# Six instead of seven fetched groups, a smaller exact top-16 search, and a reordered end of the expert stage

## The diff under test

Three things change.

- The group of the last head that was fetched becomes dense: 18 sections of 16 steps, and 6 fetched groups of 43 blocks.
- The search for the 16 best pairs takes the 8 instead of the 16 best keys of each half. Its row has 158 instead of 54 sums: every key of the first half with the best of the second (64), every key of the second half but its 8 best with the best of the first (64 places), and 30 inner pairs of ranks 1 to 8. In a dense section the 6 match_replace and 6 second max over 64 keys go, and 3 match_replace are new. In a fetched group the row number of a border pair is worked out by arithmetic and the one-hot work covers 30 instead of 54 candidates, tile by tile. The parts of a fetched group are placed by a table of sizes that also counts the pieces of the same step.
- In `front` the key, value and query products of the first two chunks are issued before the expert stage is through, in banks that are free by then; rounding of hidden tiles goes to VectorE only in the first 16 of 48 units; the residual additions of VectorE move behind the head norms; and the numbers of filler products change (14 to 24, 6 to 4).

```diff
...
-CAND = [(0, 1, 16), (1, 1, 8), (2, 2, 5), (4, 4, 3), (8, 8, 1)]
-NCAND = sum(n * m for _, n, m in CAND)
+BEST = 8
+INNER = [(0, 2, 7), (2, 2, 4), (4, 4, 2)]
+NINNER = sum(n * m for _, n, m in INNER)
+NROW = 2 * NK + NINNER
 
...
-    c["number"] = np.tile(np.arange(NCAND, dtype=np.float16)[:, None], (P, 1, TOPK))
+    c["number"] = np.tile(np.arange(2 * NK, NROW, dtype=np.float16)[:, None], (P, 1, TOPK))
...
+        FIRST_HEADS_AT = UNITS + 4
 
         def by_vector(k):
-            return k % 3 == 2
+            return k % 3 == 2 and k < NE
...
-        AFTER_TOKENS, AFTER_RETENTION, BEFORE_GATES, AFTER_EXPERTS, BEFORE_LAST_HEADS, AFTER_PROJ = 22, 20, 12, 14, 6, 16
+        AFTER_TOKENS, AFTER_RETENTION, BEFORE_GATES, AFTER_EXPERTS, BEFORE_LAST_HEADS, AFTER_PROJ = 22, 20, 12, 24, 4, 16
...
+        kv3 = [psA[0:P, 0, 0:3 * 2 * D], psB[0:P, 1, 0:3 * 2 * D], psB[0:P, 2, 0:3 * 2 * D]]
+        q3 = [psA[0:D, 1, 0:C3], psB[0:D, 0, 0:C3], psA[0:D, 1, 0:C3]]
...
+            def heads_in(u):
+
+                need_xT(NORM3, u)
+                for ti in range(3):
+                    mm = pe.matmul(kv3[u][:, ti * 2 * D:(ti + 1) * 2 * D], xT1[:, u, cols_of(ti)], wkv3[:, :], start=True, stop=True)
+                mm.then_inc(s_kv3_ps, 1)
+                if u == NU - 1:
+                    pe.wait_ge(s_q3, 1)
+                pe.matmul(q3[u], wq3[:, :], xT[:, u, :], start=True, stop=True).then_inc(s_q3_ps, 1)
...
+                if n == FIRST_HEADS_AT:
+                    pe.wait_ge(s_hid, UNITS)
+                    heads_in(0)
+            pe.wait_ge(s_gated, UNITS)
+            heads_in(1)
             turn_y(NU - 1)
             fill(AFTER_EXPERTS)
-
-            for u in range(NU):
-                if u not in TURN_NORMED.values():
-                    pe.wait_ge(s_hid, UNITS)
-                    turn_normed(NORM3, None, psA, (u,))
...
+            turn_normed(NORM3, None, psA[:, 2:3, :], (NU - 1,))
+            heads_in(NU - 1)
...
             squares(1)
-            head_root(8, 0)
-            root(9, st[:, 0, last], st[:, 1, last])
-            head_root(10, 1)
-            copy_normed(NORM3, xT, psA, (2,))
-            squares(2)
-            head_root(11, 2)
+            head_root(7, 0)
+            root(8, st[:, 0, last], st[:, 1, last])
+            head_root(9, 1)
+            root(10, st[:, 0, last], st[:, 1, last])
+            copy_normed(NORM3, xT, psA[:, 2:3, :], (NU - 1,))
+            squares(NU - 1)
+            head_root(11, NU - 1)
...
+            head_sums(0)
             last_norm(NU - 1, "stats")
             last_norm(NU - 1, "spread")
-            head_sums(0)
+            head_sums(1)
             last_norm(NU - 1, "norm")
             last_norm(NU - 1, "layer")
             last_norm(NU - 1, "stats2")
             last_norm(NU - 1, "spread2")
-            head_sums(1)
             last_norm(NU - 1, "norm2")
             for u in range(NU - 1):
-                head_norm(u, (8, 10)[u]).then_inc(s_kvm, 1)
+                head_norm(u).then_inc(s_kvm, 1)
             head_sums(NU - 1)
-            for u in range(NU):
-                residual(u)
-            c(head_norm(NU - 1, 11))
+            c(head_norm(NU - 1))
             last = kv[:, 3 * NU - 3:, :]
             c(v.tensor_tensor(last, last, hln_w[:, :].unsqueeze(1).to_broadcast([P, 3, 2 * D]), ALU.mult))
             v.tensor_tensor(last, last, hln_b[:, :].unsqueeze(1).to_broadcast([P, 3, 2 * D]), ALU.add).then_inc(s_kvn_v, 1)
+            residual(0)
             dve.wait_ge(s_kvs_ps, 1)
             v.tensor_tensor(kvs[:, :], psC[0:D, 0, 0:D], headmean[:, :], ALU.mult).then_inc(s_kvs, 1)
+            residual(1)
             for u in range(NU):
                 dve.wait_ge(s_out3, u + 1)
                 v.tensor_tensor(xT[:, u, :], xT[:, u, :], psB[0:D, u, 0:C3], ALU.add).then_inc(s_ret3, 1)
+            residual(NU - 1)
...
-FETCHED_HEADS, LAST_FETCHED = 2, 1
-FETCHED = [(h, c) for h in range(FETCHED_HEADS) for c in range(NU)] + [(H - 1, c) for c in range(NU - LAST_FETCHED, NU)]
-DENSE = [(h, c) for h in range(FETCHED_HEADS, H) for c in range(NU) if (h, c) not in FETCHED]
-SECTIONS, H_DENSE, ROW_HEADS = len(DENSE), H - FETCHED_HEADS, FETCHED_HEADS + 1
+FETCHED_HEADS = 2
+FETCHED = [(h, c) for h in range(FETCHED_HEADS) for c in range(NU)]
+DENSE = [(h, c) for h in range(FETCHED_HEADS, H) for c in range(NU)]
+SECTIONS, H_DENSE, ROW_HEADS = len(DENSE), H - FETCHED_HEADS, FETCHED_HEADS
 NP = KT // 2
 
-PIECES = {0: ("max0",), 1: ("max1",), 2: ("drop0",), 3: ("drop1",), 4: ("next0",), 5: ("next1",), 6: ("shift",), 7: ("sums",),
+PIECES = {0: ("max0",), 2: ("max1",), 5: ("shift",), 6: ("drop",), 7: ("inner",),
           8: ("smax",), 9: ("sdrop",), 10: ("snext",), 11: ("bound",), 12: ("parts",), 14: ("scale",), 15: ("low",)}
 
-SECOND_PIECES = {0: ('shift', 'sums'), 1: ('smax', 'sdrop', 'snext'), 2: ('bound', 'parts'), 3: ('scale',), 4: ('low',)}
+SECOND_PIECES = {0: ('shift', 'drop', 'inner'), 1: ('smax', 'sdrop', 'snext'), 2: ('bound', 'parts'), 3: ('scale',), 4: ('low',)}
...
-FETCH_PARTS = [(what, half) for what in ("max", "drop", "next", "where", "where_next") for half in range(2)]
-FETCH_PARTS += [(what, 0) for what in ("sums", "best", "best_where", "best_drop", "best_next", "best_where_next", "rows", "less_best")]
-FETCH_PARTS += [(what, ti) for ti in range(3) for what in ("match", "hit", "pick")] + [("weigh", 0), ("spread", 0)]
+FETCH_PARTS = [(what, half) for what in ("max", "where") for half in range(2)]
+FETCH_PARTS += [(what, 0) for what in ("drop", "keys", "row", "inner", "best", "best_where", "best_drop", "best_next", "best_where_next", "less_best")]
+FETCH_PARTS += [(what, ti) for what in ("match", "hit") for ti in range(3)] + [("half", 0)] + [("inner_key", ti) for ti in range(3)]
+FETCH_PARTS += [(what, 0) for what in ("first", "second", "outer_key", "weigh", "spread")]
+
+PIECE_SIZE = {"max0": 6, "max1": 6, "shift": 8, "drop": 9, "inner": 5, "smax": 7, "sdrop": 10, "snext": 7, "bound": 4, "parts": 8, "scale": 5, "low": 6}
+PART_SIZE = {"max": 6, "where": 9, "drop": 9, "keys": 4, "row": 7, "inner": 9, "best": 7, "best_where": 11, "best_drop": 10, "best_next": 7,
+             "best_where_next": 11, "less_best": 4, "match": 3, "hit": 5, "half": 5, "inner_key": 5, "first": 5, "second": 6, "outer_key": 5, "weigh": 4,
+             "spread": 11}
+UNIT_SIZE = 11
...
-        for k, part in enumerate(FETCH_PARTS):
-            at = first + k * (end - first) // len(FETCH_PARTS)
+
+        room = [max(1, UNIT_SIZE - sum(PIECE_SIZE[what] for what in PIECES.get(m % NP, ())) if g else 1) for m in range(first, end)]
+        room_to = list(itertools.accumulate(room))
+        sizes = [PART_SIZE[what] for what, _ in FETCH_PARTS]
+        for part, before in zip(FETCH_PARTS, itertools.accumulate([0] + sizes)):
+            at = first + next(n for n, r in enumerate(room_to) if r * sum(sizes) > before * room_to[-1])
...
-            def best_keys(s, what, rows):
...
+                    ch.send(v.max(t8[:, ti, w, :], sc[:, 3 * c + ti, w, h, :]))
+
+            def inner_pairs(chain, to, of):
+
+                o = 0
+                for a, na, nb in INNER:
+                    dst = to[:, :, o:o + na * nb].rearrange("p t (a b) -> p t a b", a=na)
+                    chain.send(v.tensor_tensor(dst, of[:, :, 0, a:a + na].unsqueeze(3).to_broadcast([P, 3, na, nb]),
+                                               of[:, :, 1, 1:1 + nb].unsqueeze(2).to_broadcast([P, 3, na, nb]), ALU.add))
+                    o += na * nb
 
...
+                if what[:-1] == "max":
+                    best_keys(s, rows[3 * int(what[-1]):][:3])
                 elif what == "shift":
 
...
-                    for w in range(2):
-                        top = t16[:, :, w, 0:1]
-                        ch.send(v.tensor_tensor(tr[:, :, w, :], t16[:, :, w, :], top.to_broadcast([P, 3, TOPK]), ALU.subtract))
-                        ch.send(v.tensor_tensor(ab[:, w, :, :], sc[:, 3 * c:3 * c + 3, w, h, :], top.to_broadcast([P, 3, NK]), ALU.subtract))
-                elif what == "sums":
-                    o = 0
-                    for a, na, nb in CAND:
-                        dst = cand[:, :, o:o + na * nb].rearrange("p t (a b) -> p t a b", a=na)
-                        ch.send(v.tensor_tensor(dst, tr[:, :, 0, a:a + na].unsqueeze(3).to_broadcast([P, 3, na, nb]),
-                                                tr[:, :, 1, 0:nb].unsqueeze(2).to_broadcast([P, 3, na, nb]), ALU.add))
-                        o += na * nb
+                    ch.send(v.tensor_tensor(tr[:, :, :, :], t8[:, :, :, :], t8[:, :, :, 0:1].to_broadcast([P, 3, 2, BEST]), ALU.subtract))
+                    for w, to in ((0, row[:, :, 0:NK]), (1, ab[:, 1, :, :])):
+                        ch.send(v.tensor_tensor(to, sc[:, 3 * c:3 * c + 3, w, h, :], t8[:, :, w, 0:1].to_broadcast([P, 3, NK]), ALU.subtract))
+                elif what == "drop":
+                    for ti in range(3):
```

(137 more changed lines are left out.)

28 lines of the change are left out of this document (5 added, 23 removed).

## The program it belongs to

```
h = concat(cls_tok, patch_embedding(x))                  # 1025 tokens x 64 for each batch element
h = h + retention(layernorm(h))
h = h + moe(layernorm(h))                                # 16 experts, top 2
h = h + linear_attention(layernorm(h))                   # 16 heads of 4, k and v normed in each head
h = h + pk_attention(layernorm(h))                       # the part below, 8 heads

def _pk(x):                                              # P = 2, NUM_KEYS = 64
    sim = einsum('pbnhd,pkhd->pbnhk', q, pk_keys)
    scores, idx = top_k(sim, 16)
    index = idx[0][..., :, None] + 64 * idx[1][..., None, :]
    score = scores[0][..., :, None] + scores[1][..., None, :]
    final_scores, pk_idx = top_k(score, 16)              # 16 of 256 pairs
    return softmax(final_scores), take_along_axis(index, pk_idx)

k = einsum('bnhk,bnhkd->bnhd', kv_scores, keys_table[ind])
v = einsum('bnhk,bnhkd->bnhd', kv_scores, values_table[ind])
out = causal_softmax_attention(q, k, v) @ Wo
```

## Where the time went without the edit

| what | value |
| --- | --- |
| time, median of 3 runs (lowest, highest) | 982.96 us (981.11, 991.93) |
| profiled execution: its time, span of its slowest core | 974.16 us, 972.4 us |
| spans of the 8 cores | 931.7 to 972.4 us |
| mean granted TensorE clock of the cores | 0.955 to 0.967 |
| busy in the span: TensorE, weight load, VectorE, ScalarE, GpSimd | 842.1, 602.9, 740.2, 513.5, 407.8 us |
| first and last table product of the 17 sections | 191.8 and 772.8 us |

### Profiler output for the unedited kernel

One profiled execution on the slowest core, in us unless ns is written; L12 is line 12 of the kernel. 1 busy time (PEld: TensorE's weight loads), 2 busy tenths in 40 slices (PEclk: granted clock), 3 DMA queues, 4 the chain that ended last, 5 costly groups with the idle time before them and its releaser, 6 DMA issues. The chain is left out here.

```text
span 972.4 us, 15367 instructions; the slowest of 8 cores (931.7 to 972.4 us)
## 1 busy us (share of the span) xinstructions
PE 842.1 (87%) x4649; PEld 602.9 (62%) x4649; DVE 740.2 (76%) x2694; ACT 513.5 (53%) x1277; POOL 407.8 (42%) x443
## 2 busy tenths in 40 slices
PE   6699867787878799989999899999998868888886
PEld 3468734554555566656666566666766557777776
DVE  1667867699997797987998799896744358877885
ACT  1328623654534355645545455545654467777775
POOL 7417721000464565665665565565663011111110
PEclk9789997899999899998999999999998979999999
DMA  9600000002112211131113111311111000000000
GB/s 209 182 1 2 1 1 0 1 1 88 33 44 98 66 39 42 43 126 33 42 41 130 38 39 42 125 44 36 44 44 28 1 13 2 1 1 1 1 1 12
DMA packets 14772, 41.25 MB, mean 42 GB/s; under 512 B 7180, under 2 KB 7342, under 8 KB 13796
## 3 DMA queue, kind: packets, MB, share of 16 engines
q0 software_dynamic: 11168, 22.35, 9.0%
q1 hardware_dynamic: 3524, 17.93, 5.9%
HBM read 39.99 MB, written 0.26 MB: 41 GB/s over the span
## 5 line engine op out<-in xcount | busy, mean ns | idle before, releaser
L1095 POOL DMA_INDIRECT memory_sb_fetched<-in_rows_dram,memory_sb_f_index x301 | 294.6, 979 | 301.4 <-PE memory_psKV L1189 116.3
L1215 PE MATMUL memory_psKV<-memory_sb_ww,kept_sb_table 128*128 128x342 f32 x1088 | 419.7, 476 | 0.0
L1554 DVE SCALAR_TENSOR_TENSOR memory_sb_ww<-memory_psS,memory_sb_ww 128x684 f32<-128x684 f32 x272 | 234.0, 861 | 72.6 <-ACT memory_sb_ww L1326 64.6
L1326 ACT ACTIVATE memory_sb_ww<-memory_psS 128x684 f32<-128x684 f32 x272 | 201.5, 749 | 157.5 <-PE memory_psS L1149 111.1
L1215 PEld LDWEIGHTS memory_psKV<-memory_sb_ww,kept_sb_table 128*128 128x128 f32 x1088 | 180.7, 194 | 19.8
L1149 PE MATMUL memory_psS<-memory_sb_stack,kept_sb_sel 128*128 128x342 f16 x544 | 125.9, 314 | 25.3 <-DVE memory_sb_ww L1554 23.0
L1189 PEld LDWEIGHTS memory_psKV<-memory_sb_f_w,memory_sb_fetched 128*128 128x128 f32 x602 | 107.3, 194 | 49.5 <-issue 3.2
L1149 PEld LDWEIGHTS memory_psS<-memory_sb_stack,kept_sb_sel 128*128 128x128 f16 x544 | 48.0, 100 | 91.8 <-DVE memory_sb_ww L1554 42.5
L1849 DVE TENSOR_TENSOR attn_sb_ex_lo<-attn_psB,attn_sb_ex_hi 114x342 fp32r<-114x342 f32 x144 | 63.3, 452 | 26.7 <-ACT attn_sb_ex_hi L1828 24.4
L1189 PE MATMUL memory_psKV<-memory_sb_f_w,memory_sb_fetched 128*128 128x8 f32 x602 | 83.4, 225 | 0.0
L1828 ACT CAST attn_sb_ex_hi<-attn_psB 114x342 fp32r<-114x342 f32 x144 | 58.1, 408 | 45.0 <-PE attn_psB L1769 43.7
(11 more groups left out here) (326 smaller groups left out, 1443.3 us busy)
## 6 DMA issues: line engine op xcount, KB each, us to landing
kept_sb_table<-in_table_dram SPq DMA_DIRECT2D x6, 2048.0 KB
memory_sb_fetched<-in_rows_dram,memory_sb_f_index POOLq DMA_INDIRECT x301
front_sb_xt<-in_x_dram SPq DMA_DIRECT2D x4, 544.0 KB, 13.6
kept_sb_table<-in_w_dram SPq DMA_DIRECT2D x2, 512.0 KB, 18.2
front_sb_wsp<-in_L_tok_W_dram SPq DMA_DIRECT2D x1, 630.0 KB
front_sb_hid_apart<-in_w_dram POOLq DMA_DIRECT2D x1, 512.0 KB, 14.6
kept_sb_table<-in_wq_dram SPq DMA_DIRECT2D x2, 256.0 KB, 22.9
kept_sb_pkeys<-in_pkeys_dram POOLq DMA_DIRECT2D x1, 512.0 KB, 21.2
```

What stands on the lines that cost most here:

```text
L1095: v.indirect_dma_start(fetched[:, n % RING, :], None, t["rows"], bass.IndirectOffsetOnAxis(f_index[:, g % 2, b:b + 1], 0)).then_inc(s_fetc ...
L1215: mm = pe.matmul(psKV[:, 0:C3], tab[:, h % 2, kt, :], ww[:, m % WW, k, :], start=False, stop=(kt == KT - 1))
L1326: act.activation(ww[:, m % WW, :, :], bank(m), ACT.Exp).then_inc(s_exp, 1)
L1554: v.scalar_tensor_tensor(ww[:, m % WW, :, :], bank(m), -SHIFT, ww[:, m % WW, :, :], ALU.is_ge, ALU.mult).then_inc(s_weight, 1)
```

## On the chip

The edit saved 4.8% of the run time.

The change takes the kernel from 982.04 us to 939.33 us (medians of 4 runs; 935.29 to 940.96 us after). The ratio on record is 0.952, with a 95% interval of 0.941 to 0.962; the two medians by themselves give 0.957. The forecast was 966 us, in a range of 952 to 983 us. In some executions of these kernels the cores of one die show a lower granted clock and the time is some per cent longer, so the times and the spans of the longer die in the experiments are medians of the other executions.

The account below looks back on a forecast made before the run. The prediction took VectorE to bound the lookup's first stretch and TensorE the stretches where VectorE is relieved. Its terms, +11 - 15 - 10 - 4 = -18 us, gave 965 us; it predicted 966 us, range 952 to 983 us.

Parts of the forecast that it names:

- The step that failed: In the lookup, ScalarE's 19.3 us of remote waits were counted as stalls the added dense section shares, within its +11 us.
- the new section: Lookup, TensorE: 16 more steps at 1.40 us add 22 us, 43 fewer blocks return 15; with turn and stalls +11 us.
- TensorE's 15 us: Lookup: 43 fewer fetched blocks, each loading two weight tiles at 0.36 us, give TensorE back 15 us.
- VectorE's relief: Lookup: less VectorE work saves 15 us in the VectorE-bound first part and 10 us later, half of TensorE's waits for weights.
- The front: Ahead of the lookup: three residual additions and idle time leave the path, saving 4 us.
- The strongest case against: TensorE already paces the whole lookup; the added section costs 16 x 1.76 us less 15, plus stalls: 988 us; no own chance.
- 1.40 us for a step without one: Lookup, TensorE's pace: 1.85 us a step with blocks at 0.36 us each, so about 1.40 us for a step without a block.

## Afterwards

### Why the prediction was wrong

**The main cause.** Some three quarters of the gain come from stalls of ScalarE on one die of the chip that grow with the gathers, and the forecast had no such term. In a stall ScalarE stands still though its input lies ready, and the other engines come to wait for it; the four cores of the other die, called quiet here, have none. Beside the experiments the slowest core of the kernel before took 972.7 us, 38 us over the cores of its quiet die (median 934.9 us); after the change it took 939.3 us, 13 us over them (926.3 us). So 25 of 33 us lie in that distance; with the 982.0 us measured beside the change it would be 34 of 43 us. Two runs show that the gathers do it. With 43 gathers added to the changed kernel whose rows nobody reads, 301 in all as before, it took 975.5 us, while the quiet die stayed at 926.0 us. The changed kernel with a seventh fetched group, and 301 gathers, took 962.0 us; with all the work of that group on VectorE and TensorE, but 45 gathers left out, it took 936.5 us, while the quiet die stayed at 912.9 us. ScalarE's waits with a remote releaser, which no engine of its own core is seen to end, were 32 to 91 us a core on the stalled die with 301 gathers (three kernels) and 4 to 29 us with 256 or 258 (five kernels). What on the chip, or in the recording of the profile, turns gathers into stalls stays open.

**The step that failed** is the one that counted ScalarE's 19.3 us of remote waits in 340 us as a share that each step carries, and so as a cost of the new section. They belong to the gathers and to one die only. The hint was in the numbers before: of cores with the same program and the same amount of work, core 0 took 936.5 us at a granted clock of 0.961 and core 5 took 969.0 us at 0.962. The profile was read on the slowest core alone, and its pace from stretches of 37 us with 20 steps, beside which that core has others with 16. One look at core 0, where no such wait occurs, would have split the 581 us of the lookup into 539 us of work and some 40 us of stalls. Making the group dense was then priced only for its work, and the 43 gathers that go with it were priced as TensorE's 15 us.

**The new section: right, where nothing stalls.** Forecast was +11 us for 16 more steps and 43 fewer blocks. On the quiet die it cost 10.8 us with the old search (934.9 to 945.7 us) and 13.6 us with the new one (912.7 to 926.3 us). On the metric the same edit brings 14 us (972.7 to 958.4 us) and 23 us (962.0 to 939.3 us): the sign turns.

**VectorE's relief: right at the start of the lookup, too large later.** The forecast was 25 us, 15 at the start of the lookup and 10 later. With the front left as before and six fetched groups, the new search with its placement brought 12.8 us on the quiet die (945.7 to 932.9 us) and 14.2 us on the metric (958.4 to 944.1 us). The start came nearly as forecast: on quiet cores the first 64 steps took 141 us before and 127.5 us after. Later a step went from 1.91 to 1.88 us by the search and its placement with seven groups in both kernels, and from 1.85 to 1.83 us with six: 6 and 4 us in all, where 10 were forecast. Over the whole lookup a quiet core took 539 us for 272 steps before (core 0) and 539 us for 288 after (core 4), 1.98 and 1.87 us a step. TensorE's waits for the weights at its weight loads fell from 43.5 to 17.4 us on those cores, more than forecast, and the later steps didn't get shorter by as much; what held them instead is not shown.

**The front: right.** Forecast 4 us; 4.8 us on the metric, 6.6 us on the quiet die.

**The strongest case against** was that TensorE sets the pace everywhere, which would have given 988 us. It counted 16 x 1.76 us for the new section, a fetched block in each step, though the section brings no blocks; at the prediction's own 1.40 us for a step without one it is 6 us less. The part of it that was true, a section dearer than a fetched group, is what the quiet die shows; the sum there came to -8.6 us where -18 us were forecast. The rest of the gain was nowhere in the list of rivals.

**The placement by sizes** is worth little: with the parts of five groups spread evenly again the kernel took 943.7 us, 4.4 us more, and 2.3 us more on the quiet die.

### What to carry to other kernels

When the metric is the slowest of several cores that run the same program, compare a fast core with a slow one before pricing a change: what differs between them is no work of the kernel, and it can be the larger term. Price a gather not only by its issue and by its use but by what it does to the other engines; here 43 unused ones cost 36 us on the slowest core and nothing on the cores of the quiet die. And where two ways to do the same work differ in gathers, measure both numbers of them, since the cheaper one on a quiet core (seven fetched groups, 912.7 us) was the dearer one on the chip (962.0 us).

### What the hardware showed that was not expected

- The stalls don't grow in proportion: 258 gathers over the same stretch give 10 to 21 us of them a core with the new search, 301 give 38 to 91 us. They were short in all five kernels with 256 or 258 gathers and long in all three with 301. The traces speak for the rate and against the total number: after, 15 of the 17 waits on cores 0 to 3 end before 345 us and the other two at 444 and 448 us, though the gathers go on to about 700 us. In the two stretches of 37 us from 265 us, 23 or 24 gathers begin on each of these cores, and 18 to 22 in each full one after them; before, the stalled cores had 20 to 25 in all of them, and stalls to the end. In the three other kernels with 258 gathers (the old search with six groups, the change without its front, and the change with evenly placed parts) 54 of 61 waits end before 345 us; with seven groups of which 45 gathers are left out, a few go on to 503 us. No run changed the rate alone, or the bytes.
- They come on one die only, either one, and only between the first and the last gather: on core 4 before, the first ends at 250.1 us and the last at 734.4 us, and the gathers go from 241.3 to 746.2 us. Attention, 200 us without gathers, has none.
- ScalarE is the engine that stops most, in pieces of up to 6.6 us before (8.9 us with the new search and seven groups). GpSimd and VectorE have such waits too, GpSimd 6 to 15 us a core before, on the same die only. The cause on the chip stays open.
- The traces of these cores have gaps of their own: the line for the six table loads gives a median of 8.2 us to landing on core 0 before and none on core 4, as below. The gaps are widest where the stalls are. After, from 250 to 350 us, where most stalls lie, the trace of stalled core 3 holds 330 records of landings and that of quiet core 4 holds 1010; from 350 to 700 us, with few stalls, 2118 and 3029. So recording and stalling may have to do with each other, and all times here come from executions with recorded spans: whether a kernel would stall without any recording is not shown.

```profile
...
kept_sb_table<-in_table_dram SPq DMA_DIRECT2D x6, 2048.0 KB, 8.2
...
```

```profile
...
kept_sb_table<-in_table_dram SPq DMA_DIRECT2D x6, 2048.0 KB
...
```

- The Trainium skill, DMA: Bandwidth & Descriptors, section "Why a DMA increments its semaphore by 16 and not by 1", says that for a DMA issued from GpSimd all 16 engines post their increment, whatever its shape. The kernel's waits on its gathers count by 16, in agreement. That would make 688 semaphore writes of 43 gathers, an estimate from the page's 16. The traces of the quiet cores agree: they hold 5663 to 5683 records of landings before and 4973 to 5025 after, some 670 fewer. No run here shows whether it is these, or the rows, that ScalarE's stalls depend on.
- VectorE's searches cost little for their length: max, index and replacement take 0.31 to 0.32 us over 158 elements and 0.21 to 0.22 us over 64.
